# Values projected two graphs ahead and behind y, and the second transposed chunk of every graph copied by VectorE

**Trace summary.** One profiled execution on the slowest core, in us unless ns is written; L12 is line 12 of the kernel. 1 busy time (PEld: TensorE's weight loads), 2 busy tenths in 40 slices (PEclk: granted clock), 3 DMA queues, 4 the chain that ended last, 5 costly groups with the idle time before them and its releaser, 6 DMA issues.

```text
span 381.4 us, 7604 instructions; the slowest of 8 cores (379.8 to 381.4 us)
## 1 busy us (share of the span) xinstructions
PE 345.0 (90%) x2496; PEld 296.4 (78%) x2496; DVE 267.9 (70%) x1074; ACT 218.3 (57%) x722; POOL 175.7 (46%) x250
## 2 busy tenths in 40 slices
PE   2798898887899999999999999999999799888976
PEld 1577677776678899899899899899978587777755
DVE  3828666779877887677667667778725684758894
ACT  3444777799653454545664433656532487848781
POOL 3140366396742547554545433566502127416552
PEclk9999999999999999999999999999999989999999
DMA  7921009212000033030023030012001000000101
GB/s 185 271 90 49 0 2 162 67 64 65 2 0 2 1 65 103 2 125 0 2 73 94 0 125 1 1 27 79 2 0 64 1 2 1 2 23 21 42 25 62
DMA packets 13078, 18.11 MB, mean 47 GB/s; under 512 B 880, under 2 KB 13040, under 8 KB 13040
## 3 DMA queue, kind: packets, MB, share of 16 engines
q1 hardware_dynamic: 12896, 17.44, 16.8%
q10 hardware_dynamic: 144, 0.20, 0.1%
HBM read 16.06 MB, written 1.57 MB: 46 GB/s over the span
## 4 chain that ended last, share of the span: by engine, by line
PE 74%; DVE 13%; ACT 6%; issue 2%; DMA 2%; POOL 2%; SPq 0%; POOLq 0%; DVEq 0%
PE bank L338 18%; PE bank L340 17%; PE bank L339 17%; PE bank L586 5%; DVE probs L1063 5%; PE bank L601 4%; PE bank L599 4%; DVE row_abs L1073 3%; PE bank L472 3%; ACT probs L714 2%; ACT probsT L723 2%; PE bank L486 2%; DMA weights<-weight 2%; PE bank L577 2%; PE bank L451 1%
## 5 line engine op out<-in xcount | busy, mean ns | idle before, releaser
L338 PE MATMUL bank<-weights_high,odd_high 128*128 128x384 f32 x240 | 91.9, 383 | 6.5 <-ACT probsT L723 6.5
L714 ACT ACTIVATE probs<-probs,neg_row_max 128x128 f32<-128x128 f32 x192 | 74.6, 398 | 10.5 <-DVE row_abs L1073 10.4
L339 PE MATMUL bank<-weights_low,odd_high 128*128 128x384 f32 x240 | 80.5, 335 | 0.0
L930 POOL TENSOR_TENSOR probs<-probs,inv_kept 128x512 f32<-128x512 f32 x44 | 45.6, 1063 | 68.1 <-DVE inv_kept L1081 68.1
L340 PE MATMUL bank<-weights_high,odd_high 128*128 128x384 f32 x216 | 72.6, 336 | 0.0
L338 PEld LDWEIGHTS bank<-weights_high,odd_high 128*128 128x128 f32 x240 | 45.3, 189 | 11.6 <-ACT probsT L723 8.4
L1063 DVE CUSTOM_DVE_ANT_0 probs<-adj,bank 128x128 f32<-128x128 f32 x192 | 43.4, 283 | 15.0 <-PE bank L451 14.7
L339 PEld LDWEIGHTS bank<-weights_low,odd_high 128*128 128x128 f32 x240 | 45.3, 189 | 3.0
L340 PEld LDWEIGHTS bank<-weights_high,odd_high 128*128 128x128 f32 x216 | 40.5, 188 | 0.0
L1183 DVE TENSOR_TENSOR qT<-bank,vectors 128x384 f32<-128x384 f32 x48 | 26.6, 555 | 18.1 <-PE bank L340 18.0
L714 ACT ACTIVATION_READ_ACCUMULATOR probs<-probs,neg_row_max 128x1 f32 x192 | 37.6, 196 | 0.0
(11 more groups left out here) (107 smaller groups left out, 827.6 us busy)
## 6 DMA issues: line engine op xcount, KB each, us to landing
weights<-weight SPq DMA_DIRECT2D x17, 576.0 KB, 5.3
vectors<-vector SPq DMA_DIRECT2D x19, 192.0 KB, 7.8
x<-x_in SPq DMA_DIRECT2D x8, 192.0 KB, 8.0
y_out<-x SPq DMA_DIRECT2D x8, 192.0 KB, 1.9
adj<-adj_in SPq DMA_DIRECT2D x2, 256.0 KB, 8.9
consts<-consts_in ACTq DMA_DIRECT2D x1, 192.0 KB, 3.7
```

What stands on the lines that cost most here:

```text
L338: pe.matmul(to, left_high, right_high, start=c == 0, stop=False)
L339: pe.matmul(to, left_high, right_low, start=False, stop=False)
L714: ins = act.activation(probs[:, a % 2, h], probs[:, a % 2, h], ACT.Exp, scale=-1.0, bias=neg_row_max[:, a % 2, h:h + 1], accum_out=row_sum ...
L930: pool.tensor_tensor(probs[:, a % 2, at], probs[:, a % 2, at], inv_kept[:, a % 2, at].unsqueeze(2).to_broadcast([128, PER_CHUNK, NODES]), ...
```

**Timings so far.**

| what | value |
| --- | --- |
| time, median of 3 runs | 384.07 us |
| profiled execution: its own time, its span | 383.63 us, 381.4 us |
| busy over the span: TensorE, VectorE, ScalarE, GpSimd | 345.0 (90%), 267.9 (70%), 218.3 (57%), 175.7 us (46%) |
| granted TensorE clock of the 8 cores | 0.996 to 1.000 |
| chain that ended last, by engine | TensorE 74%, VectorE 13%, ScalarE 6% |
| copy of a transposed chunk, 128x512: ScalarE L723, VectorE L1097 | 582 ns, 682 ns mean |
| first transposes of steps 1, 2, 3, 4 and 5 of the late pass, in the chain | 326.05, 338.08, 345.82, 353.70, 359.56 us |
| TensorE idle before a transpose, until GpSimd's probabilities are ready (L930) | 7.6 us, 15 times |

**Task.**

```python
def attention(h, bias, Wq, Wk, Wv, bv, Wo, bo):
    q = (h @ Wq.T).reshape(b, n, 12, 32)
    k = (h @ Wk.T).reshape(b, n, 12, 32)
    v = (h @ Wv.T + bv).reshape(b, n, 12, 32)
    scores = einsum("bqhd,bkhd->bhqk", q, k) * 384 ** -0.5 + bias   # bias: 2 * adj, then adj
    scores = where(any(scores != 0, -1), scores, -inf)
    p = nan_to_num(softmax(scores, -1))
    return einsum("bhqk,bkhd->bqhd", p, v).reshape(b, n, 384) @ Wo.T + bo

x = x + attention(h(x), ...)
x = x + convolution_1(h(x), adj)
x = x + convolution_2_and_3(h(x), adj)
x = x + attention(h(x), ...)
```

**Modification.** The values of graph `a + 2` are made in step `a` instead of those of `a + 4`, and stand behind y of `a - 1` on TensorE; `start_attention` makes values for two graphs instead of four. The second transposed chunk of graphs 0 to 4 of each pass is copied by VectorE, as that of graphs 5 to 7 already was. VectorE splits the transposed `h` of the second group before the last two chunks of scores of the second graph, ScalarE rounds it one group of exponentials earlier, and VectorE splits the heads of `a - 1` before the bias of `a + 2`.

```diff
--- before.py
+++ after.py
@@ -47,7 +47,7 @@
 SPLIT_IN_STEP = {0: 3, 1: 4, 2: 5, 3: 6, 9: 7, 11: 8, 13: 9, 17: 10, 19: 11, 21: 12, 25: 13, 26: 14, 28: 15, 32: 16}
 VECTORS = 5
 
-PROBS_BY_VECTOR = ((5, 1), (6, 0), (6, 1), (6, 2), (7, 1), (7, 2))
+PROBS_BY_VECTOR = (*((t, 1) for t in range(5)), (5, 1), (6, 0), (6, 1), (6, 2), (7, 1), (7, 2))
 
 VALUES = 6
 
@@ -203,13 +203,12 @@
         def uses_of_pair(late):
             first = [] if late else ([("h", 0, 2)] + [("q", 0, m) for m in range(CHUNKS)]
                                      + [("k", 0, m) for m in range(CHUNKS)])
-            begin = ([("v", 0, 0), ("v", 1, 0), ("v", 2, 0), ("h", 1, 2), ("v", 3, 0)]
-                     + [("q", 1, m) for m in range(CHUNKS)])
+            begin = [("v", 0, 0), ("v", 1, 0), ("h", 1, 2)] + [("q", 1, m) for m in range(CHUNKS)]
             steps = []
             for t in range(GRAPHS):
                 steps += [("t", t, m) for m in range(CHUNKS)]
-                if t + 4 < GRAPHS:
-                    steps.append(("v", t + 4, 0))
+                if t + 2 < GRAPHS:
+                    steps.append(("v", t + 2, 0))
                 steps += [("k", 1, m) for m in {0: (0,), 1: (1, 2)}.get(t, ())]
             return first + begin + steps
 
@@ -509,10 +508,8 @@
                 project_v(a0)
                 project_v(a0 + 1)
                 scores(a0 + 1)
-                project_v(a0 + 2)
                 for c in range(CHUNKS):
                     transpose_h(n, c)
-                project_v(a0 + 3)
                 for m in range(CHUNKS):
                     project_q(n, m)
 
@@ -523,12 +520,11 @@
                     scores(a + 2)
                     transpose_probs(a, 1)
                     transpose_probs(a, 2)
-                    if t + 4 < GRAPHS:
-                        project_v(a + 4)
+                    if t > 0:
+                        project_out(a - 1)
+                    project_v(a + 2)
                     if t == 1:
                         project_k(n, 1)
-                    if t > 0:
-                        project_out(a - 1)
                     weigh_values(a, 0)
                     weigh_values(a, 1)
                     weigh_values(a, 2)
@@ -738,14 +734,14 @@
                     square_x(FIRST_LATE)
                     normalise_of_step(FIRST_LATE)
                 exponentials(a0, 1)
-                exponentials(a0, 2)
                 for c in range(CHUNKS):
                     round_hT(n, c)
+                exponentials(a0, 2)
                 exponentials(a0 + 1, 0)
+                keep_q(n, 0)
                 exponentials(a0 + 1, 1)
-                keep_q(n, 0)
+                keep_q(n, 1)
                 exponentials(a0 + 1, 2)
-                keep_q(n, 1)
                 keep_q(n, 2)
 
             def attention_step(u, a):
@@ -1125,13 +1121,11 @@
                 find_abs(a0, 2)
                 add_bias(a0 + 1, 0)
                 find_abs(a0 + 1, 0)
-                add_bias(a0 + 1, 1)
-                add_bias(a0 + 1, 2)
-                keep_v(a0 + 2)
-                find_abs(a0 + 1, 1)
                 for c in range(CHUNKS):
                     split_hT(n, c)
-                keep_v(a0 + 3)
+                add_bias(a0 + 1, 1)
+                find_abs(a0 + 1, 1)
+                add_bias(a0 + 1, 2)
                 invert_sums(a0)
                 find_abs(a0 + 1, 2)
                 invert_sums(a0 + 1)
@@ -1141,19 +1135,18 @@
                 if t + 2 < GRAPHS:
                     if t > 1:
                         keep_y(a - 2)
-                    add_bias(a + 2, 0)
                     if t > 0:
                         split_headsT(a - 1)
+                    add_bias(a + 2, 0)
                     keep_probsT(a, 1)
                     find_abs(a + 2, 0)
                     add_bias(a + 2, 1)
                     if t > 0:
                         invert_sums(a + 1)
                     find_abs(a + 2, 1)
-                    if t + 4 < GRAPHS:
-                        keep_v(a + 4)
                     add_bias(a + 2, 2)
                     find_abs(a + 2, 2)
+                    keep_v(a + 2)
                     if t == 1:
                         keep_k(n, 1)
                 else:
```

**Effect.** Run time went down by 2.2%.

| | before | after |
| --- | --- | --- |
| time, median | 384.06 us | 375.77 us |
| ratio, 95% interval | | 0.978, [0.9766, 0.9794] |
| profiled execution: its own time, its span | 383.63, 381.4 us | 375.20, 373.0 us |
| granted TensorE clock of the 8 cores | 0.996 to 1.000 | 0.990 to 1.000 |

The kernel became 8.3 us faster. One of the four executions of each kernel ran slower, with a lower granted clock on one die (400.37 and 411.16 us): these two stand in the medians but not in the ratio, and the median of the three others after the change is 375.48 us.

A forecast was written before the change was run, and what follows sets the result against it. TensorE was taken to bound most of both attention passes, stopped by three waits. Gains of 2.7 and 3.0 us less a 1.6 us loss made 4.1 us a pass, 8.2 for both; less about 1 us, 377.0 us, range 373.5 to 381.5.

The forecast's parts named there:

- The start gives 2.7 us in each pass: Start of each attention pass: VectorE's copy, maximum search and eight heads' bias no longer precede the splits, gaining 2.7 us.
- Steps 1 to 3 give 1.1, 0.8 and 0.8 us: Values' product waiting for ScalarE's second-chunk copy: y fills the gap, limited by VectorE's work rising to about 7.0 us.
- Step 0 gives 0.3 us: First step of each attention pass: counted as 0.3 us gained, within 3.0 us for steps 0 to 3 together.
- VectorE's copy frees the bank in time and is part of the gain: Steps 1 to 3: with y filling the gap, VectorE frees the bank, giving back at most some 1.2 us each.
- Steps 4 and 5 lose 1.6 us in each pass: Moved values' products and copies load nearly full VectorE: step 4 grows to about 7.0 us, step 5 by some 0.5.
- About 1 us off for moments and small waits: Whole kernel: about 1 us off the gain for VectorE's moments in the early pass's last steps and small new waits.
- The strongest way to the other side: VectorE bounds from step 0, 0.7 us lost in twelve steps, about 392 us; slower by over 2% had chance 0.03.

**Why the prediction was right.**

**The main cause.** The 8.3 us come from two changes of order of about the same weight, and VectorE's copies are no part of the gain. First, the start of each attention pass: making the values of two graphs there instead of four, and splitting the transposed h earlier, shortened it by 3.8 us in the early pass and 2.6 us in the late one. With the start put back to its old form, and the steps making the values they made before, the kernel took 380.5 us, so this part is worth 4.75 us; part of the 6.4 us is lost again to the clock, as told below. Second, the steps: y of the graph before now stands on TensorE where the values' product used to wait for a bank of PSUM (1.16 us of idle TensorE in a step), with the heads that y needs split ahead of the bias. Those two moves alone, put into the kernel before, gave 379.9 us, 4.2 us less. The whole change with its copies back on ScalarE took 374.3 us, so that the three parts in this order are 4.2 us for the two moves, 5.6 us for the start, and 1.5 us lost by VectorE's copies. The second part also carries the first: with the start as changed but values ahead of y, and VectorE making the copies, the kernel took 385.9 us, 10.1 us more than with y ahead, since the values' products then wait again in steps 1 to 5. No run parts the fewer values at the start from the earlier splits.

Step by step:

- *The start gives 2.7 us in each pass, the work of VectorE that stood ahead of the splits.* Right in kind: 3.8 us early and 2.6 us late. In the early pass the splits do start 2.7 us earlier. Another 1.1 us, in both passes, comes from the new order of the PSUM banks, which the prediction left out: TensorE had waited for all three splits of h, the last of which frees the first queries' bank, and now starts after the first, so that two splits of 0.6 us run beside the matmuls. In the late pass the splits start only 1.6 us earlier, because VectorE then waits 1.08 us for ScalarE's rounding. There the 2.7 us forecast came out by luck.
- *Steps 1 to 3 give 1.1, 0.8 and 0.8 us.* Right in kind, sized too small: 1.35, 1.0 and 1.1 early, 1.35, 1.0 and 1.2 late, 3.5 us a pass against 2.7. The prediction took something off because VectorE would rise to about 7.0 us a step; it was busy 6.3 to 6.5 us in steps 2 and 3, and TensorE waited for it no longer there.
- *Step 0 gives 0.3 us.* Wrong: it lost 0.4 us in each pass. It has no y to put into the gap, so its values' product waits 0.62 us in the early pass for VectorE's copy, where it had waited 0.24 us for ScalarE's. With the copies back on ScalarE it took 7.5 us again.
- *VectorE's copy frees the bank in time and is part of the gain.* Wrong: with the copies on ScalarE and all else kept, the kernel took 374.3 us against 375.8. y takes 9 matmuls, longer than ScalarE is late, and in late steps 3 and 4 TensorE was then busy 6.50 of 6.50 us; with the copies VectorE was busy 6.76 of 6.91 us in step 4.
- *Steps 4 and 5 lose 1.6 us in each pass, since VectorE is nearly full there.* The size is right, by luck: step 4 lost 1.1 and 1.0 us, and all from step 5 on 0.5 to 0.6 us. The reason was misread. The 5.70 us of VectorE's work belong to a window of 7.00 us and not to the step of 5.9 us, in which VectorE was busy 4.59 of 5.93 us. The products of values cost little in step 4: with the start and the values of before, step 4 kept its 7.0 and 6.9 us, TensorE waited 1.6 us in it for GpSimd's probabilities, and only 0.5 us a pass came back behind it. Late step 4 took 5.93 us before the change, 6.24 with y and the split of the heads moved, 6.49 with the new start and its values as well, and 6.91 with VectorE's copies too; so the copies have the largest share there. Early it took 5.93, 7.15, 7.49 and 7.01 us: there the two moves alone cost 1.2 us and the copies gave some back.
- *About 1 us off for moments and small waits.* The amount was about right by luck. What took it is the granted clock: on five of eight cores it was at 0.50, which is 1.2 GHz, for some 7 us around the start of the late queries, and they took 7.9 to 8.2 us instead of 6.2. Their late pass took 80.8 to 81.3 us, that of the three other cores 79.1 to 79.2. The fall was there before the change as well, on six cores, but ended before the queries began. The Trainium skill, "TensorE: Matmul & The Clock Gate", Part 1, says that the slow clock is the default and activity releases it, and that the watch runs free of the kernel, so that the same kernel comes out differently from run to run. By that, cores with the same program may differ; the trace agrees, as core 2 kept 1.00 and core 0 did not with the same wait of 1.83 us on both.
- *The strongest way to the other side, VectorE as the bound in all steps with nothing gained at the start.* It did not come. VectorE is busy 92% of step 2 and 96 to 98% of steps 3 and 4, and less of the steps ahead of them (76 and 71%). But the same order with values ahead of y did end slower than the kernel before, by 1.8 us: the margin was the place of one product.

The time forecast, 377.0 us, is 1.2 us above the one measured, and larger errors cancel in it. Over both passes the start was taken 1.1 us too small and steps 1 to 3 1.6 us too small; step 0 was taken 1.3 us too good, and the clock took 1.65 us where 1 us had been set aside for other things. The chances leaned the wrong way: 0.55 for a time within 2% of before, 0.42 for the gain of over 2% that came.

**What to carry to other kernels.**

Where TensorE waits for a copy out of a shared PSUM bank, first look for a product that uses another bank and whose operands are ready; then see what those operands wait for on the other engines and move that too, as TensorE's move without VectorE's gave 1.8 us of 4.2. Before moving a copy to a second engine, ask whether the wait is still there once the order has changed: here it was not, and the copy only filled VectorE. And where a chain gets shorter, look at the granted clock where the work now starts, since a fall that used to end within a wait can come to lie under the matmuls, as it did here for 1.65 us.

**What the runs showed of the hardware.**

With no TensorE wait near it longer than 1.83 us, the granted clock of most cores fell from 1.00 to 0.50 at the late start, on six cores before the change (behind waits of 0.72 and 1.82 us) and on five after it (behind 0.72 and 1.83 us, with a wait of 0.83 us about the moment of the fall). The matmuls of 512 columns then took 0.63 us by the trace and not 0.39, and the 27 of the queries 7.9 to 8.2 us and not 6.2. Before the change the fall cost nothing: the starts of the two cores that kept 1.00 and of the six that fell are alike, 14.18 to 14.21 us. In two of the other orders the clock fell once more, near 96 us, on seven cores of eight, with no wait longer than 1.92 us.

When nine more matmuls filled the wait of 1.83 us, the time was 374.5 us, no longer than the 375.8 us without them: 1.6 us of extra matmuls in a wait cost nothing here. In the profiled execution six cores of eight kept 1.00 and not three, and the falls that stayed lasted 3.4 us and not 6.8. By the mean clocks of two further executions of each, the number of cores that fell was the same (3 and 4), so that fewer falls are not shown.
